# Expert outputs added up in memory by the scatters, instead of two copies per token added at the end

## The chip, the cores and the metric

The kernel runs on one core of a Trainium2 chip. The metric is the device time of one execution in microseconds; shorter is better. The trace is one profiled execution, and its times count from the start of the span.

## The reference

For 8 sequences of 256 tokens with 128 features, the layer adds two branches of the normalised input to the input. One is a gated recurrence over each sequence, with elementwise gates. The other, in which the change lies, is a mixture of 8 experts of which each token uses two:

```python
xn = _layernorm(x)
logits = einsum('btd,de->bte', xn, gate_w)
probs = softmax(logits)
expert_weights, expert_indices = top_k(probs, 2)
expert_weights = expert_weights / expert_weights.sum(-1, keepdims=True)
for i in range(8):
    wi = where(expert_indices == i, expert_weights, 0.0).sum(-1)
    h = silu(xn @ w1[i]) * (xn @ w3[i])          # 128 -> 512
    out = out + (h @ w2[i]) * wi[..., None]      # 512 -> 128
x = x + recurrence(xn) + out
```

There are T = 2048 tokens, all in float32.

## The kernel before

The core keeps all weights in SBUF (`split`), as a high and a low part, since each float32 product is made of three products of rounded parts. After the normalisation and the routing, the 4096 pairs of token and expert are sorted by expert into NB = 39 blocks of 128 slots, of which each belongs to one expert. Slots that hold no token are empty. `index[:, b, 0]` holds the token row that each slot of block b reads, `index[:, b, 1]` the row to which its result goes.

A block goes through the engines like this. POOL gathers 128 rows of `xn_rows` (a copy in memory) into `xg` with an indirect DMA (L348), four blocks ahead. TensorE turns `xg` (L843), multiplies by w1 and w3 (L835 to L837), turns the product `hb` (L859) and multiplies by w2 into `y_ps` (L871, L873). ScalarE and VectorE make the rounded parts and the gate in between. VectorE's `result` (L691 to L696) sums the two halves of `y_ps` into `yb`, which has LOOP = 4 buffers, and POOL scatters `yb` into the memory tensor `y_rows` with a second indirect DMA (L354). `y_rows` has one row for each token's first choice, one for its second (T rows further on), and 128 rows for each block for its empty slots. So no row is written twice, and the scatters are not ordered among each other. `down` (TensorE) waits for the `yb` of the block before, as `y_ps` is a single buffer, and `result` waits until the scatter four blocks back has landed, since it reuses its buffer.

Each engine executes its own queue in order. POOL's queue, written out in L358 to L369, alternates: the gather of block b+4, then the scatter of block b-2. The recurrence's VectorE work is mixed in between the blocks, once in four blocks.

SP issues all large transfers: inputs and weights first, then `xn_rows` (L291, after the shares of the experts are known), and at the end, when the last four scatters have landed, `y_rows` back into SBUF: the first choices in two pieces of 512 KB, then the second choices in four of 256 KB (L295 to L300). VectorE adds each piece to `base` as it arrives (L758 to L766), and SP stores `base` in four pieces as the second additions are done (L301 to L304).

Of the kernel before, what the change touches and what calls it, by code (L numbers as in the profile page):

```python
# [14 lines left out]
ALU = mybir.AluOpType  # L15
ACT = mybir.ActivationFunctionType
AX = mybir.AxisListType
F32 = mybir.dt.float32
# [5 lines left out]
P = 128  # L24
TOP_K = 2
# [4 lines left out]
LOOP = 4  # L30
# [13 lines left out]
def bcast(ap, pattern, offset=0):  # L44

    return bass.AP(ap.tensor, ap.offset + offset, [list(ap.ap[0])] + pattern)


def mixed_layer(nc, x, Wf, Wi, Wh, gate_w, w1, w3, w2, out):
    B, S, D = x.shape  # L50
    E, _, F = w1.shape
    T = B * S
    NT = T // P
    FC = F // P
    NSET = TOP_K * NT
    NB = T * TOP_K // P + E - 1
# [4 lines left out]
    x_rows = x.rearrange("b (h p) d -> p (b h) d", p=P)  # L61
    out_rows = out.rearrange("b (h p) d -> p (b h) d", p=P)
    xn_rows = nc.dram_tensor("xn_rows", [T, ROW], F32).ap()
    y_rows = nc.dram_tensor("y_rows", [(TOP_K * NT + NB) * P, D], F32).ap()

    with ExitStack() as ctx:
        def sb(name, shape, dt=F32):
            return ctx.enter_context(nc.sbuf_tensor(name, shape, dt))

        def sem(name):  # L70
            return ctx.enter_context(nc.semaphore(name))
# [6 lines left out]
        raw = split[:, LO, :].bitcast(F32)  # L78
# [13 lines left out]
        dump_row = sb("dump_row", [P, NB])  # L92
# [35 lines left out]
        in_row = sb("in_row", [P, P, NSET], F16)  # L128
        in_block = sb("in_block", [P, NB, NSET], F16)
        inv1 = sb("inv1", [P, TOP_K, NB])  # L130
        second = sb("second", [P, NB])
        is_first = sb("is_first", [P, NB])
        any1 = sb("any1", [P, NB])
        empty = sb("empty", [P, NB])
        dest_a = sb("dest_a", [P, NB])
        index = sb("index", [P, NB, 2], I32)
        passed = sb("passed", [1, NB, E])
        expert_f = sb("expert_f", [1, NB])
# [5 lines left out]
        base = xn[:, :, 0:D]  # L144
# [11 lines left out]
        slot_share = sb("slot_share", [P, 2])  # L156
        yb = sb("yb", [P, LOOP, D])

        y_back_at = [raw[:, k * T:(k + 1) * T].rearrange("p (t d) -> p t d", d=D) for k in range(TOP_K)]

        bank = [ctx.enter_context(nc.psum_tensor(f"bank{n}", [P, 512], F32)) for n in range(8)]

# [23 lines left out]
        routing_step = sem("routing_step")  # L186
# [10 lines left out]
        index_ready = sem("index_ready")  # L197
# [25 lines left out]
        hT_lo_ready = sem("hT_lo_ready")  # L223
        y_ps_ready = sem("y_ps_ready")
        yb_ready = sem("yb_ready")
        scattered = [sem(f"scattered{j}") for j in range(LOOP)]
        y_back = [sem(f"y_back{n}") for n in range(2 + 4)]
        first_added = sem("first_added")
        out_ready = sem("out_ready")
        out_stored = sem("out_stored")  # L230

# [2 lines left out]
        QT = NT // 4  # L234
# [10 lines left out]
        def need(eng, what, g, c):  # L245

            if g is not None:
                eng.wait_ge(what, g * LOOP + (c + 1))
            elif c >= 0:
                eng.wait_ge(what, c + 1)  # L250

        def landed(eng, what, g, c):

            turns = c // LOOP + 1
            if g is not None:
                eng.wait_ge(what[c % LOOP], g * 16 + 16 * turns)
            elif c >= 0:
                eng.wait_ge(what[c % LOOP], 16 * turns)
# [13 lines left out]
        @block.sync  # L272
        def _(sp):
            for q in range(4):
                sp.dma_start(xs[:, q * QT:(q + 1) * QT, :], x_rows[:, q * QT:(q + 1) * QT, :]).then_inc(x_in[q], 16)
            sp.dma_start(gate_sb[:, :], gate_w).then_inc(cols_in, 16)
            for n, src in enumerate((Wf, Wi, Wh)):
                sp.dma_start(gru_cols[:, n:n + 1], src.rearrange("g o i -> g (o i)")).then_inc(cols_in, 16)
            for n in range(6):
                experts = slice(n % 2 * 4, n % 2 * 4 + 4)  # L280
                dst = raw[:, n * RAW:(n + 1) * RAW]
                if n // 2 == W2:
                    sp.dma_start(dst.rearrange("p (e c d) -> p e c d", e=4, c=FC),
                                 w2[experts].rearrange("e (c p) d -> p e c d", p=P)).then_inc(raw_in[n], 16)
                else:
                    sp.dma_start(dst.rearrange("p (e f) -> p e f", e=4),
                                 (w1, w3)[n // 2][experts].rearrange("e p f -> p e f")).then_inc(raw_in[n], 16)

            sp.wait_ge(xn_ready, 4)
            sp.wait_ge(share_step, 3)  # L290
            sp.dma_start(xn_rows.rearrange("(t p) d -> p t d", p=P), xn[:, :, :]).then_inc(xn_stored, 16)  # L291

            for b in range(NB - LOOP, NB):
                landed(sp, scattered, None, b)
            for k, pieces in ((0, 2), (1, 4)):  # L295
                for n in range(pieces):
                    tiles = slice(n * NT // pieces, (n + 1) * NT // pieces)
                    rows = slice(k * T + tiles.start * P, k * T + tiles.stop * P)
                    sp.dma_start(y_back_at[k][:, tiles, :], y_rows[rows, :].rearrange("(t p) d -> p t d", p=P)  # L299
                                 ).then_inc(y_back[2 * k + n], 16)  # L300
            for q in range(4):  # L301
                sp.wait_ge(out_ready, q + 1)
                sp.dma_start(out_rows[:, q * QT:(q + 1) * QT, :], base[:, q * QT:(q + 1) * QT, :]
                             ).then_inc(out_stored, 16)  # L304
            sp.wait_ge(out_stored, 64)

        @block.gpsimd
        def _(pool):
            nc.gpsimd.iota(count_up[:, :], [[1, P]], base=0, channel_multiplier=0,
                           allow_small_or_imprecise_dtypes=True).then_inc(count_up_ready, 1)  # L310
            nc.gpsimd.memset(ident[:, :], 0.0).then_inc(consts_zero, 1)
            nc.gpsimd.memset(before[:, :], 1.0).then_inc(consts_zero, 1)
            nc.gpsimd.memset(keep_going[:, :, :], 1.0).then_inc(consts_zero, 1)
            nc.gpsimd.memset(ones[:, :], 1.0).then_inc(consts_ready, 1)
# [8 lines left out]
            for tile, pattern, start, per_partition in (  # L323
                    (expert_worth[:, :], [[-1, E]], E, 0), (block_edge[:, :], [[P, NT]], 0, 0),
                    (block_no[:, :], [[1, NB]], 0, 0), (token_no1[:, :], [[0, TOP_K], [P, NT]], 1, 1),
                    (dump_row[:, :], [[P, NB]], TOP_K * T + 1, 1)):
                nc.gpsimd.iota(tile, pattern, base=start, channel_multiplier=per_partition,  # L327
                               allow_small_or_imprecise_dtypes=True).then_inc(consts_ready, 1)
            pool.wait_ge(cols_in, 64)
# [21 lines left out]

            def scatter(b):
                need(pool, yb_ready, None, b)
                nc.gpsimd.indirect_dma_start(  # L354
                    y_rows, bass.IndirectOffsetOnAxis(ap=index[:, b, 1:2], axis=0), yb[:, b % LOOP, :], None
                ).then_inc(scattered[b % LOOP], 16)

            pool.wait_ge(index_ready, 1)  # L358
            pool.wait_ge(xn_stored, 16)
            for b in range(LOOP):  # L360
                gather(b)
            pool.wait_ge(index_ready, 2)
            for b in range(NB):
                if b + LOOP < NB:
                    gather(b + LOOP)
                if b >= 2:
                    scatter(b - 2)
# [92 lines left out]
        def _(dve):  # L460
# [167 lines left out]
            def difference(h):  # L628
# [9 lines left out]
            dve.wait_ge(routing_step, 26)  # L638
            nc.vector.tensor_tensor(any1[:, :], inv1[:, 0, :], inv1[:, 1, :], ALU.add).then_inc(routing_step, 1)
            nc.vector.tensor_scalar(is_first[:, :], inv1[:, 1, :], 0.0, None, ALU.is_equal)  # L640
            nc.vector.tensor_scalar(second[:, :], inv1[:, 1, :], 0.0, float(T), ALU.is_gt, ALU.mult
                                    ).then_inc(routing_step, 1)
            dve.wait_ge(routing_step, 28)
            nc.vector.tensor_scalar(index[:, :, 0], any1[:, :], -1.0, 0.0, ALU.add, ALU.max).then_inc(index_ready, 1)
            nc.vector.scalar_tensor_tensor(out=empty[:, :], in0=any1[:, :], scalar=0.0, in1=dump_row[:, :],
                                           op0=ALU.is_equal, op1=ALU.mult).then_inc(routing_step, 1)
            nc.vector.scalar_tensor_tensor(out=dest_a[:, :], in0=any1[:, :], scalar=-1.0, in1=second[:, :],
                                           op0=ALU.add, op1=ALU.add).then_inc(routing_step, 1)
            dve.wait_ge(routing_step, 30)
            nc.vector.tensor_tensor(index[:, :, 1], dest_a[:, :], empty[:, :], ALU.add).then_inc(index_ready, 1)  # L650

            difference(0)
            softplus(1)
# [37 lines left out]
            def result(g, c):  # L691
                need(dve, y_ps_ready, g, c)

                landed(dve, scattered, g, c - LOOP)
                nc.vector.tensor_reduce(yb[:, c % LOOP, :], y_ps.rearrange("p (n d) -> p d n", n=2), AX.X, ALU.add  # L695
                                        ).then_inc(yb_ready, 1)  # L696

# [58 lines left out]


            dve.wait_ge(base_ready, B)  # L758
            for k, pieces in ((0, 2), (1, 4)):
                for n in range(pieces):  # L760
                    tiles = slice(n * NT // pieces, (n + 1) * NT // pieces)
                    dve.wait_ge(y_back[2 * k + n], 16)
                    if k == 1:
                        dve.wait_ge(first_added, n // 2 + 1)
                    nc.vector.tensor_tensor(base[:, tiles, :], base[:, tiles, :], y_back_at[k][:, tiles, :], ALU.add
                                            ).then_inc(out_ready if k == 1 else first_added, 1)  # L766

        @block.tensor
        def _(pe):
# [177 lines left out]
```

## Time and profile before

| | us |
|---|---|
| median of 3 runs | 203.17 |
| lowest and highest of them | 202.6, 203.63 |
| span of the profiled execution | 202.5 |
| TensorE busy | 153.3 (76%) |
| VectorE busy | 155.2 (77%) |
| POOL busy | 104.0 (51%) |
| ScalarE busy | 92.1 (46%) |

For the profiled execution the profile gives the span alone; the time of a run counts a little around it. Of the span, the first 56 us hold the input, the normalisation, the routing and the recurrence's gates, 56 to 187 the expert blocks, and the rest the end. PE is TensorE's matmul, DVE is VectorE, ACT is ScalarE; SPq and POOLq are the queues that issue. "PEclk" is TensorE's granted clock as a share of 2.4 GHz. In a row of the timeline, brackets tell how long the engine had been idle, and what released it.

### The profile page before, as it was taken

The numbers are of one execution on the slowest core, as the hardware profiler recorded it, in microseconds if no ns is written. First come the engines' busy times: TensorE is split into PE (matmuls) and PEld (weight loads), VectorE is DVE, ScalarE is ACT, GpSimd is POOL, SyncE is SP. The second block draws the span as 40 slices with busy tenths as digits, with TensorE's granted clock in tenths as the row PEclk, the third lists the DMA queues.
The fourth block names the chain that finished last, engine by engine and source line by source line (L and its number), as shares of the span: only waits on it lengthen the run. The fifth ranks groups of instructions, "written<-read, shape, count | busy, mean of one in ns | idle before, by whom it ended". The sixth has DMA issues, their size and how long they took to land.

```text
span 202.5 us, 3918 instructions
## 1 busy us (share of the span) xinstructions
PE 153.3 (76%) x1025; PEld 130.6 (65%) x1026; DVE 155.2 (77%) x368; ACT 92.1 (46%) x143; POOL 104.0 (51%) x101
## 2 busy tenths in 40 slices
PE   4981900491999899989989899898998989995000
PEld 2771800380888688969968689697896878984000
DVE  1999599899984876886969879697796978973063
ACT  8360950499325554544544454443544535441000
POOL 4017499280075455765747647477475674234100
PEclk9996555599579999999999999999999999999555
DMA  5999900090011111111111111112111132100398
GB/s 163 266 369 358 279 17 0 0 206 5 3 30 36 26 29 53 42 43 39 54 39 39 51 28 52 39 39 52 35 43 39 39 52 32 33 26 26 105 297 233
DMA packets 16727, 16.80 MB, mean 83 GB/s; under 512 B 2160, under 2 KB 12400, under 8 KB 16720
## 3 DMA queue, kind: packets, MB, share of 16 engines
q1 hardware_dynamic: 14224, 11.56, 19.9%
q0 software_dynamic: 2496, 5.16, 10.3%
q8 instruction: 3, 0.05, 0.1%
q14 instruction: 4, 0.03, 0.0%
HBM read 12.04 MB, written 4.67 MB: 83 GB/s over the span
## 4 chain that ended last, share of the span: by engine, by line
PE 63%; DVE 21%; DMA 6%; issue 4%; SPq 2%; ACT 2%; POOL 0%; POOLq 0%; DVEq 0%
PE bank L871 11%; PE bank L859 9%; PE bank L835 9%; PE bank L837 9%; PE bank L836 8%; PE bank L775 5%; PE bank L873 4%; DVE xn L492 4%; DMA split<-y_rows 3%; PE bank L843 2%; DVE is_choice L533 2%; DVE picked L584 2%; DVE hits L525 2%; DMA xs<-in_L_attn_x_t_dram 2%; SPq L299 2%
## 5 line engine op out<-in xcount | busy, mean ns | idle before, releaser
L354 POOL DMA_INDIRECT y_rows<-yb,index x39 | 38.9, 999 | 39.1 <-DVE yb L695 29.1
L348 POOL DMA_INDIRECT xg<-xn_rows,index x39 | 40.0, 1026 | 24.9 <-issue 12.6
L871 PE MATMUL bank<-split,hT_hi 128*128 x156 | 41.3, 342 | 1.0 <-DVE yb L695 1.0
L688 DVE TENSOR_TENSOR hT_lo<-bank,hT_hi 128x512 fp32r<-128x512 f32 x39 | 26.9, 689 | 14.7 <-ACT hT_hi L442 14.7
L442 ACT ACTIVATE hT_hi<-bank 128x512 fp32r<-128x512 f32 x39 | 23.4, 599 | 29.8 <-PE bank L859 29.8
L680 DVE SCALAR_TENSOR_TENSOR hb<-silu,slot_share,bank 128x512 f32<-128x512 f32 x39 | 29.0, 745 | 8.0 <-PE bank L837 7.9
L873 PE MATMUL bank<-split,hT_lo 128*128 x156 | 34.8, 223 | 0.0
L835 PE MATMUL bank<-split,xg_hi 128*128 x78 | 34.2, 439 | 0.0
L837 PE MATMUL bank<-split,xg_lo 128*128 x78 | 30.8, 395 | 0.0
L775 PE MATMUL bank<-ident,ones 128*128 128x256 bf16 x186 | 28.6, 322 | 3.0 <-POOL dump_row L327 3.0
L436 ACT ACTIVATE silu<-bank 128x512 f32<-128x512 f32 x39 | 23.4, 600 | 16.2 <-PE bank L837 16.2
L836 PE MATMUL bank<-split,xg_hi 128*128 x78 | 30.7, 394 | 0.0
L871 PEld LDWEIGHTS bank<-split,hT_hi 128*128 128x128 f32 x156 | 29.5, 189 | 1.2 <-issue 1.1
L335 POOL TENSOR_TENSOR split<-split 128x2048 fp32r<-128x2048 f32 x5 | 22.7, 4560 | 14.5 <-ACT split L377 14.5
L873 PEld LDWEIGHTS bank<-split,hT_lo 128*128 128x128 f32 x156 | 29.9, 192 | 0.0
L859 PE MATMUL bank<-ident,hb 128*128 128x128 f32 x156 | 23.9, 275 | 6.5 <-issue 4.3
L859 PEld LDWEIGHTS bank<-ident,hb 128*128 128x128 f32 x156 | 18.7, 141 | 14.5 <-issue 9.5
L775 PEld LDWEIGHTS bank<-ident,ones 128*128 128x128 bf16 x186 | 21.5, 118 | 7.6 <-issue 2.6
L430 ACT ACTIVATE xg_hi<-bank 128x128 fp32r<-128x128 f32 x39 | 10.8, 277 | 19.2 <-PE bank L843 19.2
L695 DVE TENSOR_REDUCE yb<-bank 128x128 f32<-128x256 f32 x39 | 16.2, 414 | 1.4 <-PE bank L873 1.4
L837 PEld LDWEIGHTS bank<-split,xg_lo 128*128 128x128 f32 x78 | 14.6, 188 | 3.6
L835 PEld LDWEIGHTS bank<-split,xg_hi 128*128 128x128 f32 x78 | 15.2, 195 | 2.0
(116 smaller groups left out, 198.8 us busy)
## 6 DMA issues: line engine op xcount, KB each, us to landing
split<-in_L_ffn_w_dram SPq DMA_DIRECT2D x4, 1024.0 KB, 10.2
xn_rows<-xn SPq DMA_DIRECT2D x1, 1040.0 KB, 7.1
xs<-in_L_attn_x_t_dram SPq DMA_DIRECT2D x4, 256.0 KB, 4.1
split<-y_rows SPq DMA_DIRECT2D x2, 512.0 KB, 4.7
split<-y_rows SPq DMA_DIRECT2D x4, 256.0 KB, 5.4
out_dram<-xn SPq DMA_DIRECT2D x4, 256.0 KB, 2.6
xg<-xn_rows,index POOLq DMA_INDIRECT x39, 2.6
y_rows<-yb,index POOLq DMA_INDIRECT x39, 2.3
```

The source lines that it names most:

```text
L348: nc.gpsimd.indirect_dma_start(xg[:, j, :], None, xn_rows, bass.IndirectOffsetOnAxis(ap=index[:, b, 0:1], axis=0)).then_inc(gathered[j], 16)
L354: nc.gpsimd.indirect_dma_start(y_rows, bass.IndirectOffsetOnAxis(ap=index[:, b, 1:2], axis=0), yb[:, b % LOOP, :], None).then_inc(scattere ...
L436: nc.scalar.activation(silu[:, c % 2, :], gate_ps[c % 2][:, :], ACT.Silu).then_inc(silu_ready, 1)
L680: nc.vector.scalar_tensor_tensor(out=hb[:, c % 2, :], in0=silu[:, c % 2, :], scalar=slot_share[:, c % 2:c % 2 + 1], in1=up_ps[c % 2][:, :] ...
L688: nc.vector.tensor_tensor(hT_lo[:, c % 2, :], hT_ps[:, :], hT_hi[:, c % 2, :].bitcast(F32), ALU.subtract).then_inc(hT_lo_ready, 1)
L775: nc.tensor.matmul(bank[idle_bank][:, 2 * P:], ones[:, :], ident[:, :].bitcast(BF16), start=True, stop=True)
L835: nc.tensor.matmul(out_ps, xg_hi[:, j, :], weights(HI, at, F), start=True, stop=False)
L836: nc.tensor.matmul(out_ps, xg_hi[:, j, :], weights(LO, at, F), start=False, stop=False)
L837: return nc.tensor.matmul(out_ps, xg_lo[:, j, :], weights(HI, at, F), start=False, stop=True)
L859: last = nc.tensor.transpose(hT_ps[:, f * P:(f + 1) * P], hb[:, c % 2, f * P:(f + 1) * P], ident[:, :])
L871: nc.tensor.matmul(y_ps.rearrange("p (n d) -> p n d", n=2), hT_hi[:, j, rows], split[:, :, bass.ds(w_at, D)], start=(f == 0), stop=False)
L873: last = nc.tensor.matmul(y_ps[:, P:2 * P], hT_lo[:, j, rows], weights(HI, w_at, D), start=False, stop=(f == FC - 1))
```

## The change

The memory tensor `y_rows` becomes `y_sum`, with one row for each token and 128 rows for all empty slots together. It is zeroed first: POOL clears an SBUF tile `zeros`, and SP stores it 17 times over, in one transfer of 1.1 MB that stands between the weights and `xn_rows`. Each scatter adds to the rows that it finds instead of writing them (`compute_op=ALU.add`). As two blocks may hold the same token, POOL waits before each scatter until all scatters before it have landed; a single semaphore, `added_up`, counts them. VectorE's `result` waits for the scatter four blocks back as before, by that semaphore. The index of the destination is simpler (`second` and `dest_a` go). At the end SP reads `y_sum` in four pieces of 256 KB, and VectorE makes four additions, not six.

```diff
-    y_rows = nc.dram_tensor("y_rows", [(TOP_K * NT + NB) * P, D], F32).ap()
+    y_sum = nc.dram_tensor("y_sum", [T + P, D], F32).ap()
@@ sync engine
+            sp.wait_ge(zeros_ready, 1)
+            sp.dma_start(y_sum.rearrange("(t p) d -> p t d", p=P), bcast(zeros[:, :], [[0, NT + 1], [1, D]])
+                         ).then_inc(sum_zero, 16)
             sp.wait_ge(xn_ready, 4)
             sp.wait_ge(share_step, 3)
             sp.dma_start(xn_rows.rearrange("(t p) d -> p t d", p=P), xn[:, :, :]).then_inc(xn_stored, 16)
 
-            for b in range(NB - LOOP, NB):
-                landed(sp, scattered, None, b)
-            for k, pieces in ((0, 2), (1, 4)):
-                for n in range(pieces):
-                    tiles = slice(n * NT // pieces, (n + 1) * NT // pieces)
-                    rows = slice(k * T + tiles.start * P, k * T + tiles.stop * P)
-                    sp.dma_start(y_back_at[k][:, tiles, :], y_rows[rows, :].rearrange("(t p) d -> p t d", p=P)
-                                 ).then_inc(y_back[2 * k + n], 16)
+            sp.wait_ge(added_up, 16 * NB)
+            for q in range(4):
+                sp.dma_start(y_back_at[:, q * QT:(q + 1) * QT, :],
+                             y_sum[q * QT * P:(q + 1) * QT * P, :].rearrange("(t p) d -> p t d", p=P)
+                             ).then_inc(y_back[q], 16)
@@ gpsimd
             nc.gpsimd.memset(ident[:, :], 0.0).then_inc(consts_zero, 1)
+            nc.gpsimd.memset(zeros[:, :], 0.0).then_inc(zeros_ready, 1)
...
-                    (dump_row[:, :], [[P, NB]], TOP_K * T + 1, 1)):
+                    (dump_row[:, :], [[0, NB]], T + 1, 1)):
...
             def scatter(b):
                 need(pool, yb_ready, None, b)
+
+                if b > 0:
+                    pool.wait_ge(added_up, 16 * b)
                 nc.gpsimd.indirect_dma_start(
-                    y_rows, bass.IndirectOffsetOnAxis(ap=index[:, b, 1:2], axis=0), yb[:, b % LOOP, :], None
-                ).then_inc(scattered[b % LOOP], 16)
+                    y_sum, bass.IndirectOffsetOnAxis(ap=index[:, b, 1:2], axis=0), yb[:, b % LOOP, :], None,
+                    compute_op=ALU.add).then_inc(added_up, 16)
...
             pool.wait_ge(index_ready, 2)
+            pool.wait_ge(sum_zero, 16)
@@ vector
-            nc.vector.tensor_scalar(second[:, :], inv1[:, 1, :], 0.0, float(T), ALU.is_gt, ALU.mult
-                                    ).then_inc(routing_step, 1)
-            dve.wait_ge(routing_step, 28)
+            dve.wait_ge(routing_step, 27)
...
-            nc.vector.scalar_tensor_tensor(out=dest_a[:, :], in0=any1[:, :], scalar=-1.0, in1=second[:, :],
-                                           op0=ALU.add, op1=ALU.add).then_inc(routing_step, 1)
-            dve.wait_ge(routing_step, 30)
-            nc.vector.tensor_tensor(index[:, :, 1], dest_a[:, :], empty[:, :], ALU.add).then_inc(index_ready, 1)
+            dve.wait_ge(routing_step, 28)
+            nc.vector.scalar_tensor_tensor(out=index[:, :, 1], in0=any1[:, :], scalar=-1.0, in1=empty[:, :],
+                                           op0=ALU.add, op1=ALU.add).then_inc(index_ready, 1)
@@ result(g, c)
-                landed(dve, scattered, g, c - LOOP)
+                if g is not None:
+                    dve.wait_ge(added_up, g * (16 * LOOP) + 16 * (c - LOOP + 1))
+                elif c >= LOOP:
+                    dve.wait_ge(added_up, 16 * (c - LOOP + 1))
@@ end of vector
-            for k, pieces in ((0, 2), (1, 4)):
-                for n in range(pieces):
-                    tiles = slice(n * NT // pieces, (n + 1) * NT // pieces)
-                    dve.wait_ge(y_back[2 * k + n], 16)
-                    if k == 1:
-                        dve.wait_ge(first_added, n // 2 + 1)
-                    nc.vector.tensor_tensor(base[:, tiles, :], base[:, tiles, :], y_back_at[k][:, tiles, :], ALU.add
-                                            ).then_inc(out_ready if k == 1 else first_added, 1)
+            for q in range(4):
+                tiles = slice(q * QT, (q + 1) * QT)
+                dve.wait_ge(y_back[q], 16)
+                nc.vector.tensor_tensor(base[:, tiles, :], base[:, tiles, :], y_back_at[:, tiles, :], ALU.add
+                                        ).then_inc(out_ready, 1)
```

## Rows read from the trace of the kernel before

**Rows 1.** The page's first part: busy us, share and instructions of each engine.

```profile
PE 153.3 (76%) x1025; PEld 130.6 (65%) x1026; DVE 155.2 (77%) x368; ACT 92.1 (46%) x143; POOL 104.0 (51%) x101
```

**Rows 2.** Stretches: length, busy us per engine, PEclk, DMA share, GB/s.

```profile
100.00:120.00 20.00, 18.53 (x126) 16.03 (x125) 15.66 (x41) 9.35 (x19) 12.07 (x14) 1.00 0.15 40
120.00:140.00 20.00, 19.28 (x129) 16.72 (x127) 17.24 (x45) 9.56 (x21) 13.06 (x14) 1.00 0.17 46
...
190.00:202.50 12.50, 0.00 (x0) 0.00 (x0) 5.12 (x6) 0.00 (x0) 0.00 (x0) 0.50 0.94 252
```

**Rows 3.** Timeline of POOL: start, us, instruction, idle before and releaser.

```profile
71.98 1.00 POOL L354 DMA_INDIRECT y_rows<-yb,index  x1 [2.95 <-DVE slot_share L662]
...
118.67 0.99 POOL L354 DMA_INDIRECT y_rows<-yb,index  x1 [1.69 <-DVE yb L695]
119.97 0.97 POOL L348 DMA_INDIRECT xg<-xn_rows,index  x1 [0.30 <-issue]
...
127.24 0.99 POOL L354 DMA_INDIRECT y_rows<-yb,index  x1 [0.69 <-DVE slot_share L662]
...
131.18 0.99 POOL L354 DMA_INDIRECT y_rows<-yb,index  x1 [1.68 <-DVE yb L695]
...
168.68 0.99 POOL L354 DMA_INDIRECT y_rows<-yb,index  x1 [1.67 <-DVE yb L695]
...
182.93 0.97 POOL L354 DMA_INDIRECT y_rows<-yb,index  x1 [1.80 <-DVE yb L695]
185.06 0.97 POOL L354 DMA_INDIRECT y_rows<-yb,index  x1 [1.16 <-DVE yb L695]
186.90 0.97 POOL L354 DMA_INDIRECT y_rows<-yb,index  x1 [0.87 <-DVE yb L695]
```

**Rows 4.** The page's DMA issues: count, median us from issue to landing.

```profile
xg<-xn_rows,index POOLq DMA_INDIRECT x39, 2.6
y_rows<-yb,index POOLq DMA_INDIRECT x39, 2.3
```

**Rows 5.** The chain that ended last, from 186 us: start, us, what.

```profile
186.90 2.23 DMA y_rows<-yb,index
...
189.22 0.37 SPq L299
...
193.21 5.38 DMA split<-y_rows
...
198.61 0.69 DVE xn L765
```

**Rows 6.** Timeline of VectorE: the reduction ahead of the scatter at 131.18.

```profile
130.49 0.41 DVE L695 TENSOR_REDUCE yb<-bank 128x128 f32<-128x256 f32 x1
```

**Rows 7.** The page's DMA queues: packets, MB, share of 16 engines' span.

```profile
q0 software_dynamic: 2496, 5.16, 10.3%
```

**Rows 8.** Timeline of VectorE at the end: the adds of the first choices.

```profile
193.36 1.23 DVE L765 TENSOR_TENSOR xn<-xn,split 128x1024 f32<-128x1024 f32 x1 [6.74 <-DMA split<-y_rows]
195.09 2.50 DVE L765 TENSOR_TENSOR xn<-xn,split 128x1024 f32<-128x1024 f32 x3 [0.51 <-DMA split<-y_rows]
```

**Rows 9.** A stretch of the end, columns as in rows 2.

```profile
194.00:196.00 2.00, 0.00 (x0) 0.00 (x0) 1.49 (x2) 0.00 (x0) 0.00 (x0) 0.50 1.20 290
```

**Rows 10.** SP's issues around the weights and `xn_rows`; stretches from 25 to 40.

```profile
7.94 11.80 SPq L283 DMA_DIRECT2D split<-in_L_ffn_w_dram  x2
40.38 0.38 SPq L291 DMA_DIRECT2D xn_rows<-xn  x1
...
25.00:30.00 5.00, 0.58 (x3) 0.10 (x1) 4.83 (x5) 2.93 (x2) 5.00 (x2) 0.50 0.09 27
30.00:40.00 10.00, 1.84 (x10) 1.40 (x11) 9.32 (x17) 1.78 (x2) 6.66 (x2) 0.50 0.00 0
```

**Rows 11.** Timeline of VectorE and TensorE as the indices are made.

```profile
55.37 0.18 DVE L641 TENSOR_SCALAR second<-inv 128x39 f32<-128x39 f32 x1
...
53.19 9.13 PE L775 MATMUL bank<-ident,ones 128*128 128x256 bf16 x60
```

More of the change, by code:

```diff
@@ L130, in mixed_layer @@
         inv1 = sb("inv1", [P, TOP_K, NB])
-        second = sb("second", [P, NB])
         is_first = sb("is_first", [P, NB])
@@ L134, in mixed_layer @@
         empty = sb("empty", [P, NB])
-        dest_a = sb("dest_a", [P, NB])
         index = sb("index", [P, NB, 2], I32)
@@ L157, in mixed_layer @@
         yb = sb("yb", [P, LOOP, D])
-        y_back_at = [raw[:, k * T:(k + 1) * T].rearrange("p (t d) -> p t d", d=D) for k in range(TOP_K)]
+        y_back_at = raw[:, 0:T].rearrange("p (t d) -> p t d", d=D)
+        zeros = sb("zeros", [P, D])
         bank = [ctx.enter_context(nc.psum_tensor(f"bank{n}", [P, 512], F32)) for n in range(8)]
@@ L225, in mixed_layer @@
         yb_ready = sem("yb_ready")
-        scattered = [sem(f"scattered{j}") for j in range(LOOP)]
-        y_back = [sem(f"y_back{n}") for n in range(2 + 4)]
-        first_added = sem("first_added")
+        zeros_ready = sem("zeros_ready")
+        sum_zero = sem("sum_zero")
+        added_up = sem("added_up")
+        y_back = [sem(f"y_back{n}") for n in range(4)]
         out_ready = sem("out_ready")
```

## The prediction

> **What bounds the kernel now.** I read the page's busy shares first: TensorE and VectorE are both busy for three quarters of the span, POOL for half [rows 1]. That average hides stages, so the stretches come next. In the expert blocks, from 100 to 140 us, TensorE is busy for 18.5 and 19.3 us of 20 at a clock of 1.00 (2.4 GHz), VectorE for 16 and 17, POOL for 12 and 13; in the last 12.5 us TensorE and POOL do nothing and the DMA engines are full [rows 2]. So the blocks go by TensorE, and the end by transfers.
>
> The third view is POOL's own timeline, since the change lies there. One turn of four blocks takes 12.51 us: three steps from the scatter at 118.67 to that at 127.24, so 2.86 each on average, and one of 3.94 to the next at 131.18 [rows 3]; seven turns show it. Over the whole stage, 38 steps lead from 71.98 to 186.90: 3.02 us a block [rows 3]. Each scatter keeps POOL for 0.99 us, and POOL then issues a gather and idles until VectorE has the next `yb`. The page's last part gives the time from the start of an issue to the landing: 2.3 us for a scatter (SBUF to memory), 2.6 us for a gather (memory to SBUF) [rows 4]. Today nobody waits for a scatter soon: `result` waits for the one four blocks back, and SP for the last four. The chain that ended last shows the end: the last scatter takes 2.23 us to land, SP starts the first read at 189.22 and the sixth at 193.21, which lands 5.38 us later, and the last add runs at 198.61 [rows 5].
>
> **Edit 1: each scatter waits for its predecessor.** This is the edit that decides. POOL now executes, per block, gather (b+4), wait for `yb`, wait for the landing of scatter b-1, scatter b. So two scatters stand at least P = L + w apart, where L is the time from issue start to landing of an adding scatter and w is POOL's delay between a release and its next start. For w: the `yb` reduction that starts at 130.49 ends at 130.90 [rows 6] and its scatter starts at 131.18 [rows 3], 0.28 us. SP's start at 189.22 is only 0.09 us behind the landing at 186.90 + 2.23 = 189.13 [rows 5]; w lies between 0.09 and 0.28, and I take POOL's own 0.28.
>
> L doesn't occur in this trace. An adding scatter must read the row in memory, read `yb`, and write memory. Lower bound: the plain scatter's 2.3 us, if the added read hides. The gather's 2.6 contains a memory read but writes SBUF. Upper bound: a read of the gather's kind and then a write of the scatter's kind, with one issue saved, 2.6 + 2.3 - 1.0 = 3.9 us. That upper end counts the path to the rings and the completion twice, and on the other side nothing in it is paid for building more descriptors or moving a second source. I take L = 3.2, near the middle, so P = 3.48. I see no reason for less than 2.3: nothing is taken from the operation.
>
> The Trainium skill ("Collectives: The Full Stack", section on the bandwidth ceiling) says that an add in a DMA is slower because it needs two source reads on the same ring, which halves the rate. Here queue 0's packets are 10.3% of the 16 engines' span over 78 indirect DMAs [rows 7], 0.27 us of each; twice that would make L = 2.57 by that rule alone, and the time would be that of rival A below.
>
> What P does to the end follows from rows 3. If every step is bound, the last scatter starts at 71.98 + 38 x P; otherwise a later scatter begins the bound part, as 168.68 + 7 x P or 182.93 + 2 x P. For P = 3.48 the first is largest: 71.98 + 132.24 = 204.22, against 186.90 now: +17.3 us. The last landing takes 3.2 instead of 2.23: +1.0 us.
>
> Behind the waiting scatter on POOL stands the next gather. It starts 1.3 us behind the start of its scatter (118.67 to 119.97 in rows 3) and lands 2.6 us later, so 3.9 us behind it; it is for a block four ahead, and four steps are 13.9 us, so nothing is added. VectorE's `result` waits for the adding scatter four blocks back, and behind it all of VectorE's queue; through `yb` TensorE waits as well. That wait is how the chain's lag reaches them, not a second cost. TensorE's work is 0.94 of 3.02 us a block, 2.84, so it would be busy for 82% of 3.48; the clock stood at 1.00 with 18.5 us of work in 20, and at 0.50 in the last stretch without work [rows 2], and nothing shows the level at 82%. I take 1.00.
>
> **Edit 2: the end reads 1 MB instead of 2 MB.** From the start of the first read at 189.22 [rows 5], the first half of 1 MB has landed and is being added at 193.36, the second at 195.09 [rows 8]: 5.9 us for 1 MB. The whole 2 MB needs until 198.61, 9.4 us: a difference of 3.5 us. The other way to count: a stretch in the middle moves 290 GB/s [rows 9], and 1.05 MB less is 3.6 us. The reads and the output's 1 MB share the engines, so the second count holds for the whole end. I take -3.6, between -2.5 (the first quarter's fixed latency stays, and the stores bunch) and -4.3. Four adds instead of six are worth nothing by themselves, except that the last one still costs 0.69 us.
>
> **Edit 3: the sum is zeroed first.** One more 1.1 MB transfer is issued from SP behind the weights, whose last issues end at 7.94 + 11.80 = 19.74; the next is `xn_rows` at 40.38. From 25 to 40 us the DMA engines are nearly idle (share 0.09 and 0.00) [rows 10]. It takes about 4 us there, 1.1 MB at 290 GB/s, so it ends near 30. Nothing: it would cost up to 4 us if those 15 us weren't free, as `xn_rows` and the gathers stand behind it. POOL waits for it long after.
>
> **Edit 4: small things.** A memset more on POOL and two small operations fewer on VectorE (`second`, `dest_a`). `second` stands ahead of the gather's index, so that comes about 0.1 us earlier [rows 11]; TensorE is then in its 60 idle products until 62.3 and doesn't see it. Without that cover it is 0.1 us. Zero.
>
> **The sum.** +17.3 + 1.0 - 3.6 = +14.7 us. The profiled span is 202.5; the median of the runs shown, 203.2, lies 0.7 above it, and I keep those 0.7: 203.2 + 14.7 = 217.9 us.
>
> **The rivals.**
> Rival A, faster: the read of the old row is nearly hidden, L = 2.6 as the gather, P = 2.88. Then the wait is mostly over when `yb` comes, since POOL's mean step is 3.02. Only the tail's short steps, 2.13 and 1.84 (182.93, 185.06, 186.90 in rows 3), and a part of the turns are stretched: 168.68 + 7 x 2.88 = 188.84, +1.9, and 0.4 for the landing; with -3.6 that is -1.3, so 201.9. At L = 2.3 it is +1.2 + 0.1 - 3.6, so 200.9. For it: gather and scatter differ by only 0.3 us although one reads memory. Against it: no row has a DMA that both reads and writes memory by a dependent add, and the plain price leaves out the second source. The Trainium skill ("DMA: Bandwidth & Descriptors", "Latency and other measured facts") gives 0.2 us as the mean access of memory; by that L would be 2.5 and this rival would win, and gather against scatter, 0.3 us [rows 4], is near it.
> The point of turn: 71.98 + 38P + L = 186.90 + 2.23 + 3.6, with L = P - 0.28, gives P = 3.10 and L = 2.82. Below that the change gains, above it each 0.1 us of L costs 3.9 us.
> Rival B, much slower: L = 3.9 or more, P = 4.18: 71.98 + 158.84 = 230.82, +43.9, + 1.7 - 3.6 = +42, so 245.2. For it: a read, an add and a write, one after another, in each of 39 steps.
> Rival C: TensorE's clock falls to 0.50 because it now waits in each block. Work of 2.84 us a block would take 5.7; over half of the blocks that is 19 x 2.2 = +42 us on top of the forecast, 260. Against it: at such a pace TensorE would be busy throughout, and the clock was at 1.00 whenever it was [rows 2].
>
> **How the numbers follow.** Chances: forecast (L from 2.9 to 3.6) 0.50; rival A (L under 2.8) 0.22; between them, within 0.5% of no change, 0.05 (0.5% is about what a measurement of this kernel can tell from none); rival B 0.20; rival C 0.03. Faster 0.22, same 0.05, slower 0.73. The range runs from 201 (L = 2.3) to 240 (L = 3.8); what is left out is the upper part of B and C. The forecast's own range is 206 to 234.
>
> **What would show it.** In the profile after: the median from issue to landing of the adding scatters is L itself, 3.2 by me; the scatter starts are even, 3.48 apart, without the pattern of four; POOL's scatter is released by a DMA and no longer by `yb`; VectorE's `yb` waits for a DMA, and TensorE for `yb`, from about the fifth block; the distance from first read to end is 3.6 shorter. If scatters are still released by `yb`, rival A holds. The prediction is wrong if L is under 2.8, if the gathers are what the blocks wait for, or if the clock isn't 1.00 in the blocks.

## The result, and the profile after

| | before | changed |
|---|---|---|
| median, us | 202.91 | 241.06 |
| lowest and highest | 202.6, 203.63 | 240.81, 242.05 |
| span of the profiled execution | 202.5 | 238.8 |

The ratio is 1.188, with a 95% interval of 1.185 to 1.191: the changed kernel is 38 us slower. The forecast was 217.9, in a range that ended at 240.

The page of the changed kernel: its first part, TensorE's busy tenths and granted clock in 40 slices of the span, the queue of the indirect DMAs, the shares of the chain that ended last, the costliest group, and the rows that answer to [rows 4]:

```profile
PE 160.6 (67%) x1025; PEld 132.8 (56%) x1026; DVE 157.6 (66%) x364; ACT 92.1 (39%) x143; POOL 128.4 (54%) x102
...
PE   4938107669999987679868787878688588950000
...
PEclk9995555959999999999999999999999999995555
...
q0 software_dynamic: 6864, 5.16, 17.6%
...
DMA 54%; DVE 18%; issue 12%; PE 11%; ACT 2%; POOL 1%; SPq 1%; POOLq 1%; DVEq 0%; ACTq 0%
...
L359 POOL DMA_INDIRECT y_sum<-yb,index x39 | 61.9, 1587 | 56.9 <-DMA y_sum<-yb,index 51.3
...
y_sum<-zeros SPq DMA_DIRECT2D x1, 1088.0 KB, 10.1
...
xg<-xn_rows,index POOLq DMA_INDIRECT x39, 2.6
y_sum<-yb,index POOLq DMA_INDIRECT x39, 3.3
```

Read the last line first: an adding scatter takes 3.3 us from issue to landing, where the plain one took 2.3. This time is the prediction's L; its w is POOL's delay from a release to the next start. Its issue alone keeps POOL for 1.59 us instead of 0.99, and it is made of more packets (6864 in the queue, not 2496, for the same 5.16 MB). POOL's idle time ahead of the scatters is now ended by the scatter before, and DMA makes up over half of the chain that ended last. The clock line stays at 9 through the blocks, though TensorE's busy digits, mostly 8 and 9 before, sink to 7 and 8 for the most part, at times to 5 or 6.

The timeline of POOL, where the kernel before had uneven steps, 2.75 to 3.95 us in the middle [rows 3]:

```profile
70.05 1.64 POOL L359 DMA_INDIRECT y_sum<-yb,index  x1 [2.95 <-DVE slot_share L665]
...
128.27 1.59 POOL L359 DMA_INDIRECT y_sum<-yb,index  x1 [1.36 <-DMA y_sum<-yb,index]
...
132.35 1.59 POOL L359 DMA_INDIRECT y_sum<-yb,index  x1 [1.20 <-DMA y_sum<-yb,index]
136.43 1.59 POOL L359 DMA_INDIRECT y_sum<-yb,index  x1 [1.20 <-DMA y_sum<-yb,index]
...
225.97 1.55 POOL L359 DMA_INDIRECT y_sum<-yb,index  x1 [2.48 <-DMA y_sum<-yb,index]
```

The pattern of four is gone: the steps are 4.08 us in the middle and 4.10 on the mean of 38 (225.97 - 70.05 = 155.9). The chain of work shows what one step is made of:

```profile
128.27 3.32 DMA y_sum<-yb,index
131.59 0.02 issue
131.61 0.02 POOLq L358
131.63 0.52 issue
132.14 0.02 POOLq L251
132.16 0.19 issue
132.35 3.31 DMA y_sum<-yb,index
```

3.32 us until the scatter lands, then 0.76 us until POOL starts the next one. L358 is the wait for `added_up`; it ends 0.04 us after the landing. Behind it nothing holds POOL up (L251, in the helper `need`, takes 0.02 us), and yet 0.7 us pass. I had counted 0.28 for this.

At the end, SP's first read starts at 229.39, and the span ends 9.4 us later, where [rows 5] had 13.3:

```profile
229.39 2.01 SPq L299 DMA_DIRECT2D split<-y_sum  x4
233.01 3.05 SPq L304 DMA_DIRECT2D out_dram<-xn  x4
```

So the spans reconcile. The scatters take 155.9 us from first to last start, not 114.9 (+41.0); SP's first read starts 3.42 us after the last scatter, not 2.32 (+1.1); the end is 3.9 us shorter; and the first scatter starts at 70.05 instead of 71.98 (-1.9; in the runs below it lies between 69.8 and 71.7 without a pattern by kernel). That is +36.3, as 238.8 - 202.5.

### The profile page after: what moved, and what is told of

Read it like the earlier page. It is cut to its first block, busy times and chain, and to the rows that moved or that the text cites. A ratio compares the mean times of both kernels' runs of the same rounds, so it can differ in the third digit from the quotient of the medians.

```text
span 238.8 us, 3947 instructions
## 1 busy us (share of the span) xinstructions
PE 160.6 (67%) x1025; PEld 132.8 (56%) x1026; DVE 157.6 (66%) x364; ACT 92.1 (39%) x143; POOL 128.4 (54%) x102
## 3 DMA queue, kind: packets, MB, share of 16 engines
q0 software_dynamic: 6864, 5.16, 17.6%
## 4 chain that ended last, share of the span: by engine, by line
DMA 54%; DVE 18%; issue 12%; PE 11%; ACT 2%; POOL 1%; SPq 1%; POOLq 1%; DVEq 0%; ACTq 0%
DMA y_sum<-yb,index 50%; PE bank L778 4%; DVE xn L498 3%; DVE is_choice L539 2%; DVE picked L590 2%; DVE hits L531 2%; DMA split<-y_sum 2%; DVE stats L472 1%; PE bank L792 1%; DMA xs<-in_L_attn_x_t_dram 1%; PE bank L822 1%; DMA xg<-xn_rows,index 1%; DVE worth L534 1%; DVE in_row L609 1%; PE bank L862 1%
## 5 line engine op out<-in xcount | busy, mean ns | idle before, releaser
L359 POOL DMA_INDIRECT y_sum<-yb,index x39 | 61.9, 1587 | 56.9 <-DMA y_sum<-yb,index 51.3
L350 POOL DMA_INDIRECT xg<-xn_rows,index x39 | 41.3, 1060 | 23.1 <-DVE index L648 10.9
L778 PE MATMUL bank<-ident,ones 128*128 128x256 bf16 x186 | 27.7, 316 | 3.1 <-POOL dump_row L329 3.1
L778 PEld LDWEIGHTS bank<-ident,ones 128*128 128x128 bf16 x186 | 21.0, 116 | 7.3 <-issue 2.8
L846 PE MATMUL bank<-ident,xg 128*128 128x128 f32 x39 | 12.1, 311 | 17.6 <-DMA xg<-xn_rows,index 17.5
L846 PEld LDWEIGHTS bank<-ident,xg 128*128 128x128 f32 x39 | 5.4, 140 | 21.9 <-issue 21.8
## 6 DMA issues: line engine op xcount, KB each, us to landing
y_sum<-zeros SPq DMA_DIRECT2D x1, 1088.0 KB, 10.1
```

Of the source, the lines that this page charges most:

```text
L350: nc.gpsimd.indirect_dma_start(xg[:, j, :], None, xn_rows, bass.IndirectOffsetOnAxis(ap=index[:, b, 0:1], axis=0)).then_inc(gathered[j], 16)
L359: nc.gpsimd.indirect_dma_start(y_sum, bass.IndirectOffsetOnAxis(ap=index[:, b, 1:2], axis=0), yb[:, b % LOOP, :], None, compute_op=ALU.add ...
L778: nc.tensor.matmul(bank[idle_bank][:, 2 * P:], ones[:, :], ident[:, :].bitcast(BF16), start=True, stop=True)
```

## The experiments

After the result I held this as theory 1: the chain of 39 scatters sets the end, with a step of L + w, and w is 0.74 instead of 0.28 because the wait that ends last is an instruction of its own ahead of the scatter. Of two waits in the code, the one written first rides on the DMA instruction, and the other becomes an instruction ahead of it. In the changed kernel the wait for `yb` rides, and that for the landing stands ahead; the preparation of the DMA instruction can then begin only after the landing. Its rival, theory 2, was that POOL always sees a DMA's landing that late. (In the later expectations "theory 1" is this reading as it bears on that run.)

**The order of the two waits.**

```diff
-                need(pool, yb_ready, None, b)
-
                 if b > 0:
                     pool.wait_ge(added_up, 16 * b)
+                need(pool, yb_ready, None, b)
```

> The changed kernel with the two waits ahead of a scatter in the other order, so that the wait for the landing rides on the DMA instruction itself and the wait for yb stands on an instruction of its own ahead of it. Theory 1: in the changed kernel 0.45 of the 0.74 us from landing to next start are the preparation of the scatter's own instruction, which can only begin when the wait ahead of it has ended; here it is done before the landing. The delay falls to 0.28, the step from 4.10 to 3.61 us, the last scatter starts at 70.05 + 38 x 3.61 = 207.2 instead of 226.0, time 222. Theory 2: the delay belongs to every release by a DMA; nothing changes, 241.

Measured: 221.77 us, ratio 1.092 (1.089 to 1.095). First and last scatter of its profile:

```profile
70.73 1.64 POOL L358 DMA_INDIRECT y_sum<-yb,index  x1 [2.93 <-DVE slot_share L664]
...
206.53 1.55 POOL L358 DMA_INDIRECT y_sum<-yb,index  x1 [2.01 <-DMA y_sum<-yb,index]
```

That is 135.8 us over 38 steps, 3.57 each. Its page gives the landing:

```profile
y_sum<-yb,index POOLq DMA_INDIRECT x39, 3.3
```

The landing is that of the changed kernel, so w is near 0.28. The trace also shows which wait became an instruction of its own: in the changed kernel 38 waits of L358 stand among POOL's instructions, one ahead of each scatter but the first; here the wait for `added_up` has none of its own, and 38 more carry the line of `need`. Two lines changed places and gave back 19.3 us, half of the loss. Theory 2 falls.

**The same delay without a wait for a scatter.** The kernel before, with a wait that is long fulfilled riding on the scatter:

```diff
             def scatter(b):
+                pool.wait_ge(xn_stored, 16)
                 need(pool, yb_ready, None, b)
```

> The kernel before with a wait that is long fulfilled (xn_stored) riding on the scatter's DMA instruction, so that the wait for yb stands on an instruction of its own ahead of it. No scatter waits for a DMA. Theory 1 (the instruction's preparation is exposed behind the wait that ends last): the delay from the end of the yb reduction to the scatter's start grows from 0.28 to about 0.74 us wherever POOL waits for yb; the time by the last scatter's delay alone, +0.5, 203.6. Theory 2 (it belongs to releases by a DMA): the delay stays 0.28, time 203.1.

Measured: 203.86 us, ratio 1.005 (1.003 to 1.008), where theory 1 had 203.6 and theory 2 203.1. The timeline of `yb` and its scatter, and the chain at the end of its profile:

```profile
128.94 0.41 DVE L696 TENSOR_REDUCE yb<-bank 128x128 f32<-128x256 f32 x1
130.14 0.98 POOL L355 DMA_INDIRECT y_rows<-yb,index  x1 [1.68 <-DVE slot_share L663]
```

```profile
184.75 0.43 DVE yb L696
185.18 0.02 issue
185.20 0.02 POOLq L250
185.22 0.48 issue
185.70 0.22 POOLq L66
185.92 2.24 DMA y_rows<-yb,index
```

From the end of the reduction (129.35) to the scatter it is now 0.79 us, where [rows 6] and [rows 3] gave 0.28; in the chain, 185.18 to 185.92 is 0.74. So the delay hangs on where the wait stands, not on who releases it: of the four cases, a riding wait costs 0.28 us with either releaser, a wait ahead 0.74 to 0.79. What POOL does in the 0.5 us, the profile doesn't say; that it is the preparation of the DMA instruction is my reading. The label of the releaser in the row (`slot_share`) is inferred, and the `yb` rows show which one it was.

**The chain at the plain price.** The changed kernel without `compute_op=ALU.add`:

```diff
-                    y_sum, ..., yb[:, b % LOOP, :], None,
-                    compute_op=ALU.add).then_inc(added_up, 16)
+                    y_sum, ..., yb[:, b % LOOP, :], None
+                    ).then_inc(added_up, 16)
```

> The changed kernel with plain scatters: they overwrite instead of adding, so the second contribution to a token replaces the first; all waits stay. Theory 1: what costs is the landing time of an adding scatter in the chain. With the plain 2.3 us the step is 2.3 + 0.74 = 3.04, about the pace of TensorE: last scatter near 187.5, landing 1.1 us shorter, time 201 to 203, issue 0.99 us instead of 1.59. Rival: the serial order costs by itself, whatever the landing time: over 215.

Measured: 203.18 us, ratio 1.000 (0.997 to 1.002), 0.2 us above what was expected. Its output is incomplete, as a token's second contribution replaces the first. The steps:

```profile
113.47 0.98 POOL L359 DMA_INDIRECT y_sum<-yb,index  x1 [0.77 <-DMA y_sum<-yb,index]
116.49 0.98 POOL L359 DMA_INDIRECT y_sum<-yb,index  x1 [0.76 <-DMA y_sum<-yb,index]
119.51 0.98 POOL L359 DMA_INDIRECT y_sum<-yb,index  x1 [0.76 <-DMA y_sum<-yb,index]
```

3.02 each, 2.25 + 0.77. The gather behind a scatter ends 2.26 us after that scatter's start, so in the middle POOL's own queue would set nearly the same pace; in the tail, where no gathers are left, the steps are 2.97. The order costs 3.4 us against the kernel with the short end alone (199.76, below). The 38 steps take 118.2 us instead of 114.9; 2.2 of these 3.2 us arise in the last four steps, where the kernel before had 2.92 to 1.84, and the rest is a lag of the first steps that the middle doesn't wholly make up. At the plain price the order is nearly free; it is the add that makes it dear.

**The same with the waits in the other order:**

> As the changed kernel with plain scatters that overwrite instead of adding, and the two waits in the other order, so that the wait for the landing rides on the DMA instruction. This is the first rival of the prediction at its lower end: L = 2.3, w = 0.28. Theory 1: the step could be 2.5 to 2.6 us, so the chain binds only the short steps of the tail; last scatter 1.2 us later than in the kernel before, the end 3.8 us shorter, time 200.6. Theory 2 (every release by a DMA costs 0.74): as with the other order, 203.2.

Measured: 201.55 us, ratio 0.989 (0.983 to 0.996). This is rival A at its lower end (L = 2.3, w = 0.28), for which the prediction had worked out 200.9; the last scatter starts at 187.56, after steps of 2.49 from 182.59:

```profile
182.59 0.97 POOL L358 DMA_INDIRECT y_sum<-yb,index  x1 [1.78 <-DMA y_sum<-yb,index]
...
187.56 0.97 POOL L358 DMA_INDIRECT y_sum<-yb,index  x1 [1.52 <-DMA y_sum<-yb,index]
```

The prediction's rule gives 182.93 + 2 x 2.49 = 187.91 for it, and for the kernel with plain scatters in the first order 168.68 + 7 x 3.02 = 189.8, where 189.44 was measured. So the rule by which a step acts on the end holds on this side too. One of its four runs, 199.69, lies 2 us below the others; nothing here explains it.

**The end alone.** The kernel before without the reads and additions of the first choices (`for k, pieces in ((1, 4),)` in both loops):

> The kernel before with the reads of the first choices and their additions left out, so the output lacks each token's first choice: the end reads 1 MB. Theory 1: the end is bound by bytes, so it is 3.6 to 3.9 us shorter as in the changed kernel: 199.2. Rival: the end is bound by issue and latency of the last piece: only 1 to 2 us, 201.5.

Measured: 199.76 us, ratio 0.982 (0.979 to 0.986), a gain of 3.4 us, with each token's first choice left out; from the first read to the end 9.8 us instead of 13.3.

**The zeroing alone.** The kernel before with an unused `y_sum` zeroed and waited for:

> The kernel before with the zeroing of an unused y_sum added and waited for by POOL before the first scatter. My reading: the transfer ends before 40 us in idle DMA time and costs nothing, 203.1. Rival: it delays the last weights, xn_rows or the first gathers, up to +4, 207.

Measured: 203.67 us, ratio 1.001 (0.999 to 1.004). It costs nothing that can be told from none.

**Two sums.** Even and odd blocks add to tables of their own, so a scatter waits for the one two blocks back:

```diff
-                if b > 0:
-                    pool.wait_ge(added_up, 16 * b)
+                if b > 1:
+                    pool.wait_ge(added_up[b % 2], 16 * (b // 2))
                 nc.gpsimd.indirect_dma_start(
-                    y_sum, ...
+                    y_sums[b % 2], ...
```

> The changed kernel with two sums, for even and odd blocks, each with its own semaphore and zeroed first: a scatter waits for the one two blocks back, and the end reads 2 MB again. Theory 1: the chain now allows 4.07 us for two blocks and binds nothing; POOL's own queue does: 1.59 + 0.30 + 0.99 + 0.30 = 3.2 us a block, last scatter near 192, the end 3.9 us longer than in the changed kernel, time 211. Rival: adding scatters overlap so badly that each still takes 4 us: 245.

Measured: 206.44 us, ratio 1.015 (1.011 to 1.018). Its POOL timeline in the middle and at the end:

```profile
121.44 1.59 POOL L365 DMA_INDIRECT y_sum<-yb,index  x1 [0.30 <-issue]
124.63 1.59 POOL L365 DMA_INDIRECT y_sum<-yb,index  x1 [0.31 <-issue]
127.81 1.59 POOL L365 DMA_INDIRECT y_sum<-yb,index  x1 [0.30 <-issue]
...
179.45 1.55 POOL L365 DMA_INDIRECT y_sum<-yb,index  x1 [1.50 <-DVE yb L707]
...
186.72 1.55 POOL L365 DMA_INDIRECT y_sum<-yb,index  x1 [0.83 <-DVE yb L707]
```

All 39 adds are still made, 2 MB are read again, and the loss is 3.3 us instead of 38. So the adds don't cost 4 us each by themselves; it takes the serial order as well. In the middle POOL hardly idles beyond 0.30 us at a time: its own queue is the bound, at the expected 3.2 us a block. I expected 211, since I let that pace run to the end. It doesn't: over the last blocks there are no more gathers in POOL's queue, and the scatters catch up with `yb` (idle 1.50, released by `yb`).

**What makes the add dear.** Two kernels with incomplete outputs, one with half the rows (`index[0:64, ...]`, `yb[0:64, ...]`), one with half the width (`y_sum` of 64 columns):

> The changed kernel, each scatter adding only the first 64 of its 128 rows, so that the second half of each block's results is left out. If the 0.6 us that an adding issue takes more than a plain one is made per row, the issue falls from 1.59 to 0.8 to 1.3 us and L from 3.3 to 2.5 to 3.0, time 210 to 230. If it is a fixed cost of the adding form, the issue stays 1.59 and L 3.2 or more, time 237 or more.

> The changed kernel with y_sum half as wide: only features 0 to 63 of each expert result are added and read back, so the other half of the expert branch is left out of the output. Rows per scatter stay 128, bytes per row fall from 512 to 256. By row: the issue stays 1.59 us and L falls by 0.1 to 0.2 at most, step 3.95 to 4.1; with 1 to 2 us less at the end 233 to 240. By byte: L falls to 2.8 to 3.0 as with half the rows, time 223 to 228.

The scatter's row in the page of half the rows, and its landing; then the same of half the width:

```profile
L359 POOL DMA_INDIRECT y_sum<-yb,index x39 | 55.7, 1429 | 48.2 <-DMA y_sum<-yb,index 35.1
...
y_sum<-yb,index POOLq DMA_INDIRECT x39, 2.9
```

```profile
L359 POOL DMA_INDIRECT y_sum<-yb,index x39 | 61.8, 1584 | 52.0 <-DMA y_sum<-yb,index 42.2
...
y_sum<-yb,index POOLq DMA_INDIRECT x39, 3.2
```

Half the rows: issue 1.43 us, landing 2.9, and 225.5 and 229.4 us in its two runs, of which the profile is the first. Half the width: issue 1.58, landing 3.2, time 235.3. Of the cost, what moves goes by rows rather than bytes; but the issue fell by only 0.16 us, less than I expected (to between 0.8 and 1.3 us). A line through 1.43 and 1.59 leaves 1.27 at no rows at all, already more than the plain scatter's 0.99 at 128 rows, so by that estimate a part of the added 0.6 us doesn't go by rows. Two points don't settle how much.

The trace's packet records show one thing that goes by rows. The data of a plain scatter are 16 packets of 4096 bytes; those of an adding one are 128 of 512 bytes, one for each row, with half the rows 64 of 512, and with half the width 128 of 256. That these smaller packets are what makes the landing later is not shown.

**The end from two queues.** The kernel before, with the four reads of the second choices issued by ScalarE's queue instead of SP's:

> The kernel before with the four reads of the second choices at the end issued from ScalarE's queue, beside the two of the first choices from SP's; all else as before. If the end is bound by bytes alone, nothing changes beyond 0.3 us, 203.0. Rival: the six issues from one queue, 4.85 us in all, hold the transfers back at the start (the DMA share was 0.57 from 190 to 192 us); then up to 1.2 us less, 201.9, which would beat both kernels.

Measured: 204.85 us, ratio 1.009 (1.006 to 1.012): 0.9% slower, against both expectations. Its profile:

```profile
188.02 1.00 SPq L299 DMA_DIRECT2D split<-y_rows  x2
188.03 2.73 ACTq L463 DMA_DIRECT2D split<-y_rows  x4
193.52 1.23 DVE L772 TENSOR_TENSOR xn<-xn,split 128x1024 f32<-128x1024 f32 x1 [8.10 <-DMA split<-y_rows]
195.74 3.63 DVE L772 TENSOR_TENSOR xn<-xn,split 128x1024 f32<-128x1024 f32 x5 [1.00 <-DMA split<-y_rows]
197.59 2.33 SPq L303 DMA_DIRECT2D out_dram<-xn  x4
```

The issues take less time, but the piece that is needed first comes later (as I read it, because all six transfers now share the engines from the start): 5.5 us after the first issue, not 4.1 as in [rows 5, 8]. The first store starts 9.6 us after it, not 7.7. Queue order was worth more here than early issue. No kernel of this study that computes the whole output beats the one before.

## Why the prediction was wrong

**Right: which edit decides, and by what rule.** The step is L + w, and the last scatter starts at the first plus 38 steps. With the measured 3.33 and 0.75 the rule gives 4.08, and the profile shows 4.10. The two plain kernels bear it out at 3.02 and 2.49.

**Nearly right: L.** I took 3.2 between 2.3 and 3.9; it is 3.3. The added 1.0 us is 0.6 of issue and 0.4 of flight. That is 38 x 0.12 = 5 us of the miss. The number was near partly by luck: it was a middle between two bounds, and the sentence about what the upper end leaves out (more descriptors to build, a second source) gave these no price. The longer issue and the packet for each row fit it, but how the added 1.0 us divides among them isn't shown.

**The step that failed: w.** "I take POOL's own 0.28" was measured on a scatter with one wait, and the change adds a second. The trace of before has 0.28 for a wait that rides on the DMA instruction, and 0.09 for SP; I set these as the bounds of w, with nothing above them. It was 0.75: the wait that ends last became an instruction of its own ahead of the scatter. Of the 23 us that were missing, 38 x 0.47 = 18 are this term (the rest beside L's 5 is small: the time outside the span is 2.1 us where I had 0.7, and the first scatter started 1.9 us earlier); swapping the waits gave 19.3 us back. With w = 0.75 and my own L = 3.2 the sum would have been 38 x 3.95 + 71.98 = 222.1, +35.2, and with +1.0 and -3.6 the time 235.8.

The larger value stood in the trace of before. A gather has two waits too (for `xgT_ps_ready`, then for `slot_share_ready`). In the blocks the second is fulfilled while POOL still works on the scatter ahead, and so costs nothing. But once, before the first scatter, POOL waits for it:

```profile
67.12 0.22 DVE L662 SCALAR_TENSOR_TENSOR slot_share<-xg,is_first 128x1 f32<-128x1 f32 x1
...
68.09 0.94 POOL L348 DMA_INDIRECT xg<-xn_rows,index  x1 [0.92 <-PE bank L843]
```

`slot_share` ends at 67.34, and the gather starts 0.75 us later (the releaser in brackets is inferred and names the other wait). This row was the one to read w from, as it has two waits like the changed scatter.

**The range.** Its upper end, 240, is given for L = 3.8. By the prediction's own sum that L makes P = 4.08, a last scatter at 227.0 and 241.3 us. So the end of the range was 1.3 us short of its own working. With 241.3 the measured 241.06 would just have been inside, but through an L that is 0.5 us too large in place of a w that was 0.47 too small.

**Right: the end.** -3.6 against 3.9 in the span and 3.4 by itself in the experiment. The two ways of counting, by landings and by bytes, gave 3.5 and 3.6.

**Right: the zeroing and the small edits.** No cost; the transfer was issued at 19.54, took 10.1 us to land and so ended at 29.6, ten before `xn_rows`. The forecast said "near 30", though with 4 us for the transfer alone.

**Wrong, without cost: who waits in the blocks.** I wrote that VectorE's `yb` would wait for a DMA and TensorE for `yb`, and that the gather behind the waiting scatter adds nothing. The waits of the changed kernel between 75 and 220 us:

```profile
POOL y_sum L359 <- DMA y_sum<-yb,index: 46.3, 34, 2.7
...
PE bank L846 <- DMA xg<-xn_rows,index: 17.5, 21, 2.0
...
DVE yb L701 <- PE bank L876: 1.4, 1, 1.4
```

TensorE waits for the gathers, 21 times, and `yb` hardly waits. The gather of block b+4 stands behind scatter b-3, so the gathers too come only one in 4.1 us. I had counted the lead of four blocks as slack, but an engine that is faster than the gathers uses such a lead up, and then waits for each. The gather lands 1.9 + 2.6 = 4.5 us after the start of that scatter, which itself lands after 3.3 and frees a buffer of `yb`. So the lag of the chain reaches the blocks through POOL's queue order and not through the buffers. The time is the same, as the step of 4.10 is that of the chain. I listed this as a sign that would make the prediction wrong, and it came true without moving the time.

**The rivals.** A had its formula right (201.6 measured for its lower end against 200.9) but not its premise. B named a step of 4.18, near the 4.10 that came, but by a landing of 3.9 where 3.3 was measured and the same w of 0.28: the step was near by luck. C is out: the clock stood at 1.00 with TensorE busy for 14.8 of 20 us.

```profile
120.00:140.00 20.00, 14.80 (x85) 11.77 (x85) 12.54 (x30) 6.78 (x14) 12.76 (x10) 1.00 0.24 30
```

Of the two rules of the Trainium skill: the 0.2 us of a mean memory access ("DMA: Bandwidth & Descriptors", "Latency and other measured facts") would have made L 2.5, and the trace disagrees, with 3.3. The rule of the second source on the same ring ("Collectives: The Full Stack", the section on the bandwidth ceiling) points the right way, but is too small by half: the packets of queue 0 kept the 16 engines busy for 17.6% of 238.8 us, 42.0, against 9.9% of 201.1 us, 19.9, with plain scatters and the same waits. That is 0.57 us more a scatter, where twice the traffic would be 0.27 more.

## What to carry to other kernels

An operation that each time waits for its predecessor costs its whole latency, plus the delay of the release, as often as it runs; put that sum beside the pace of the loop before anything is gained elsewhere. Where two waits stand ahead of one instruction, look at which rides on it: the one that ends last should, here 0.47 us a time. And a delay is best read from a row that has as many waits as the new operation will have. Last, a transfer that is taken off the end is worth its bytes only once (3.4 us), while a chain pays per block (39 times).

## What was not expected of the hardware

- A scatter starts 0.28 us after the wait that rides on it, and 0.74 to 0.79 us after one that stands ahead of it, whether VectorE or a DMA releases it. A gather with its second wait ahead, released by VectorE, started after 0.75.
- An adding indirect scatter of 128 rows of 512 bytes keeps POOL for 1.59 us (plain 0.99) and lands after 3.3 us (plain 2.3). Half the bytes a row change the landing by 0.1 us, half the rows by 0.4.
- It is made of more packets: 6864 in the queue for 39 gathers and 39 adding scatters, 2496 with plain ones; with half the rows it was 4368. The data go one row to a packet, where the plain scatter has 4096 bytes in one.
- The clock stayed at 1.00 with TensorE busy for 74% of a stretch, with short pauses in each block.
- Six reads from two queues ended later than from one, 15.1 us from the first issue to the end instead of 13.3.
